# The six copies of a step's projections out of PSUM, moved from ScalarE to VectorE in a fused convolution-attention layer

### Which function is being tuned?

```python
# x: (8, 32, 32, 768); 12 heads of 64; mask: (12, 1024, 1024)
def _L0_conv_ref(x, sin, cos, mask, wq, bq, wk, bk, wv, bv, lepe_w, lepe_b, wo, bo):
    q = x @ wq.T + bq
    k = (x @ wk.T + bk) * scaling
    v = x @ wv.T + bv
    lepe = jax.lax.conv_general_dilated(v, lepe_w, window_strides=(1, 1), padding=[(2, 2), (2, 2)],
               dimension_numbers=('NHWC', 'HWIO', 'NHWC'), feature_group_count=C) + lepe_b
    qr = theta_shift(qh, sin, cos)      # x * cos + rotate_every_two(x) * sin, by head
    kr = theta_shift(kh, sin, cos)
    qk = jnp.einsum('bnld,bnmd->bnlm', qr, kr) + mask
    attn = jax.nn.softmax(qk, axis=-1)
    out = jnp.einsum('bnlm,bnmd->bnld', attn, vr)
    out = jnp.swapaxes(out, 1, 2).reshape(B, H, W, -1) + lepe
    return out @ wo.T + bo

x = x + _L0_conv_ref(_gn(x), ...)       # _gn: group norm with 32 groups
```

### Which lines change?

The six copies of each step (and of the start) are made by VectorE as a `tensor_scalar` (multiply, add) in place of ScalarE's `activation`. In VectorE's list a copy stands directly ahead of the masked minimum of the same iteration. ScalarE waits for the six copies of the step before ahead of the write of `biases`, and for its own tap products ahead of `pad`. In the last step of an image the last two copies stand around `output_sum` in VectorE's list, where they stood around `output_high` in ScalarE's.

```diff
@@ ScalarE
-            def copy_out(p, a):
-
-                act.wait_ge(s_proj, p * 6 + (a + 1))
-                n, half = a // 2, slice(a % 2 * HALF, (a % 2 + 1) * HALF)
-                nc.scalar.activation(v_sb[:, half] if n == 2 else kq[:, n, half], pj[:],
-                                     ACT.Identity, bias=biases[:, n:n + 1],
-                                     scale=(HD ** -0.5 if n == 0 else 1.0) / W_SCALE).then_inc(s_pev, 1)
...
-                own_biases(t + 1, jn)
+                act.wait_ge(s_pev, t * 6 + 6)
+                own_biases(jn)
                 for i in range(NQ + 5):
-                    for a in range(6):
-                        if i == 3 * a + 3 + late and not (last and a > 3):
-                            copy_out(t + 1, a)
...
                 if last:
-                    copy_out(t + 1, 4)
                     output_high(t, j)
-                    copy_out(t + 1, 5)
                 value_out(t + 1)
...
                 act.wait_ge(s_pev, t * 6 + 12)
+                act.wait_ge(s_mul, t * POOL_TAPS + POOL_TAPS)
                 pad(t)
@@ VectorE
+            def copy_out(p, a):
+                dve.wait_ge(s_bias, p + 1)
+                dve.wait_ge(s_proj, p * 6 + (a + 1))
+                n, half = a // 2, slice(a % 2 * HALF, (a % 2 + 1) * HALF)
+                nc.vector.tensor_scalar(v_sb[:, half] if n == 2 else kq[:, n, half], pj[:],
+                                        (HD ** -0.5 if n == 0 else 1.0) / W_SCALE, biases[:, n:n + 1],
+                                        ALU.mult, ALU.add).then_inc(s_pev, 1)
...
                         attended((i - LAG - 6) // NG)
+                    for a in range(6):
+                        if i == 3 * a + 3 + late and not (last and a > 3):
+                            copy_out(t + 1, a)
                     if i < NQ:
                         dve.wait_ge(s_s, t * NQ + (i + 1))
...
                 if last:
+                    copy_out(t + 1, 4)
                     output_sum(t, j)
+                    copy_out(t + 1, 5)
                     output_low(t, j)
```

More of the change, by code:

```diff
@@ L555, in _, with own_biases @@
             act.wait_ge(s_ready, 4)
-            def own_biases(p, jn):
+            def own_biases(jn):
                 nc.scalar.activation(biases[:], pbias[:, jn, :], ACT.Copy).then_inc(s_bias, 1)
-                act.wait_ge(s_bias, p + 1)
-            def copy_out(p, a):
-                act.wait_ge(s_proj, p * 6 + (a + 1))
-                n, half = a // 2, slice(a % 2 * HALF, (a % 2 + 1) * HALF)
-                nc.scalar.activation(v_sb[:, half] if n == 2 else kq[:, n, half], pj[:],
-                                     ACT.Identity, bias=biases[:, n:n + 1],
-                                     scale=(HD ** -0.5 if n == 0 else 1.0) / W_SCALE).then_inc(s_pev, 1)
             def rotated_high(p, n):
@@ L581, in pad @@
                                      v_sb[:].rearrange("p (r c) -> p r c", c=SIDE), ACT.Copy).then_inc(s_vpad, 1)
-            own_biases(0, 0)
-            for a in range(4):
-                copy_out(0, a)
+            own_biases(0)
             rotated_high(0, 0)
-            copy_out(0, 4)
-            copy_out(0, 5)
             rotated_high(0, 1)
@@ L836, in value_out @@
                                       ).then_inc(s_vev, 1)
+            for a in range(6):
+                copy_out(0, a)
             for n in range(2):
```

### What does the profiler show before the change?

The page is one execution under the profiler, slowest core; times in us unless marked ns, Lnnn a source line. Parts: engine busy times, 40 slices in busy tenths (PEclk is TensorE's granted clock), DMA queues, the critical chain, the costliest instruction groups (busy, mean ns, idle before and its releaser), DMA issues.

```text
span 4462.7 us, 75141 instructions
## 1 busy us (share of the span) xinstructions
PE 3906.8 (88%) x24632; PEld 2305.1 (52%) x24632; DVE 2941.2 (66%) x3300; ACT 2941.6 (66%) x3947; POOL 2221.1 (50%) x972
## 2 busy tenths in 40 slices
PE   3988898888988989898898988888898888988888
PEld 1555545555455554555545555455554555455554
DVE  4767747677477764677656766577656776477673
ACT  3777747677477774677656766577656777577673
POOL 2555535555355563555534555355553555445553
PEclk9999999999999999999999999999999999999999
DMA  7545544545445444544454454544545455354453
GB/s 265 173 153 167 173 151 149 158 165 176 144 156 163 152 162 162 160 165 154 157 168 160 152 161 155 167 159 145 175 144 171 157 158 189 124 177 145 157 189 111
DMA packets 223008, 721.89 MB, mean 162 GB/s; under 512 B 31168, under 2 KB 31424, under 8 KB 218560
## 3 DMA queue, kind: packets, MB, share of 16 engines
q1 hardware_dynamic: 213952, 684.41, 46.7%
q0 software_dynamic: 8832, 34.61, 2.0%
HBM read 555.84 MB, written 34.60 MB: 132 GB/s over the span
## 4 chain that ended last, share of the span: by engine, by line
PE 49%; issue 18%; ACT 13%; POOL 9%; DVE 7%; DVEq 1%; ACTq 0%; DMA 0%; POOLq 0%; SPq 0%
PE pj L692 14%; PE pv L744 10%; PE ps L798 8%; PE pt L735 8%; PE ps L727 6%; POOL dw_all L533 6%; ACT prob L638 4%; DVE kq L826 4%; POOL kq_swap L505 3%; ACT tap L613 3%; ACT p_turned L599 3%; ACT kq L565 1%; DVE ps L902 1%; PE pv L750 1%; PE ps L704 1%
## 5 line engine op out<-in xcount | busy, mean ns | idle before, releaser
L533 POOL TENSOR_TENSOR dw_all<-dw_all,tap 128x1024 f32<-128x1024 f32 x576 | 1434.4, 2490 | 906.2 <-ACT tap L613 897.6
L692 PE MATMUL pj<-xraw,w_sb 128*128 128x512 f16 x5292 | 1321.1, 388 | 285.9 <-ACT kq L565 199.7
L902 DVE CUSTOM_DVE_ANT_0 ps<-ps,mask_sb 128x1024 f32<-128x1024 f32 x768 | 939.4, 1223 | 431.6 <-PE ps L727 407.8
L638 ACT ACTIVATE prob<-ps,neg_max 128x1024 f32<-128x1024 f32 x768 | 858.4, 1118 | 373.5 <-DVE neg_max L902 372.3
L599 ACT ACTIVATE p_turned<-pt 128x1024 f32<-128x1024 f32 x768 | 785.0, 1022 | 417.7 <-PE pt L735 417.6
L735 PE MATMUL pt<-ident,prob 128*128 128x128 f32 x6144 | 837.3, 281 | 185.7 <-ACT p_turned L599 183.3
L865 DVE SCALAR_TENSOR_TENSOR dw<-v_pad,dw_cols,dw 128x1024 f32<-128x1024 f32 x480 | 943.2, 1965 | 1.7
L735 PEld LDWEIGHTS pt<-ident,prob 128*128 128x128 f32 x6144 | 737.3, 146 | 389.1 <-issue 282.5
L692 PEld LDWEIGHTS pj<-xraw,w_sb 128*128 128x128 f16 x5292 | 498.9, 100 | 838.8 <-ACT kq L565 237.4
L613 ACT ACTIVATE tap<-v_pad,dw_cols 128x1024 f32<-128x1024 f32 x672 | 788.2, 1173 | 0.1
L744 PE MATMUL pv<-p_turned,v_nat 128*64 128x256 f32 x6144 | 711.1, 384 | 0.0
(11 more groups left out here) (70 smaller groups left out, 2593.5 us busy)
## 6 DMA issues: line engine op xcount, KB each, us to landing
mask_sb<-mask_in SPq DMA_DIRECT2D x768, 512.0 KB, 3.3
kq_swap<-kq SPq DMA_DIRECT2D x196, 256.0 KB, 3.9
w_sb<-w_scr SPq DMA_DIRECT2D x50, 768.0 KB, 6.4
xraw<-xt_in SPq DMA_DIRECT2D x18, 1536.0 KB, 8.4
k_hihi<-kq_hi SPq DMA_DIRECT2D x196, 128.0 KB, 2.4
k_lolo<-kq_lo SPq DMA_DIRECT2D x196, 128.0 KB, 2.4
x_res<-xt_in SPq DMA_DIRECT2D x96, 256.0 KB, 2.9
out_t<-out_sb POOLq DMA_DIRECT2D x96, 256.0 KB, 3.0
```

The source lines that it names most:

```text
L533: nc.gpsimd.tensor_tensor(dw_all[:], tap[:, 0] if k == 1 else dw_all[:], dw[:] if k == DW_AT else tap[:, n % 2], ALU.add).then_inc(s_add, 1)
L638: nc.scalar.activation(prob[:, i % NPROB, :], ps[:, i % 2].rearrange("p a n -> p (a n)"), ACT.Exp, scale=-1.0, bias=neg_max[:, i:i + 1], a ...
L692: mm = nc.tensor.matmul(pj[:], w_sb[:, n, k, s, :], xn[:, k, m, h * HALF:(h + 1) * HALF], start=(y == 0), stop=(y == PER - 1))
L902: nc.vector.tensor_tensor_reduce(out=ps[:, i % 2].rearrange("p a n -> p (a n)"), in0=ps[:, i % 2].rearrange("p a n -> p (a n)"), in1=mask_ ...
```

### How fast was the old version?

| | before |
|---|---|
| time, median of 3 runs | 4463.99 us (4454.4 to 4476.3) |
| the profiled execution, time | 4464.34 us |
| its span in the profile | 4462.7 us |
| TensorE matmuls, busy | 3906.8 us (88%) |
| VectorE, busy | 2941.2 us (66%) |
| ScalarE, busy | 2941.6 us (66%) |
| GpSimd, busy | 2221.1 us (50%) |
| mean granted clock of TensorE | 0.974 of full speed |

### What did the forecast say?

TensorE, busy 88% of the span, was taken to bound the kernel. Per step 1.4 + 1.0 - 1.1 - about 0.5 (later minima) = 0.8 us gained, times 48 about 40 us: 4425 us, 4360 to 4500 for 8 in 10.

### Did it help?

New time over old: 1.0524, so slower.

| | before | after |
|---|---|---|
| time, median | 4462.55 us | 4697.22 us (4695.65 to 4701.32) |
| ratio, with 95% interval | | 1.0524 [1.0497, 1.0551] |
| span of the profiled execution | 4462.7 us | 4694.0 us |
| TensorE matmuls busy | 3906.8 us | 4008.2 us |
| VectorE busy | 2941.2 us | 3000.6 us |

What follows compares the result with a forecast made beforehand.

Steps and rivals of the forecast that it cites:

- the loss at tile 9: Iteration 9: the rotation's sum holds VectorE until 2012.56, so TensorE resumes at about 2013.3, not 2012.17; 1.1 us lost a step.
- The copy itself costs the same on VectorE: Each copy out of PSUM: 0.69 us on ScalarE, 691 ns on VectorE; some 4.1 us a step changes engines.
- At tile 3: Iteration 3: the copy can follow VectorE's tap, so TensorE loses almost none of its 1.46 us; 1.4 us gained a step.
- At tile 12: Iteration 12: most of TensorE's 1.07 us wait is saved as in iteration 3; 1.0 us gained a step.
- At tile 15: Iteration 15: a longer rotation delays the copy, but TensorE waits there for a transpose copy anyway; no term in the sum.
- The strongest way to a slower kernel: VectorE's copies delay minima by 0.7 us in three of six places, rotations hold `pj` longer; 4510 us; slower by over 0.5%: 0.25.

### Why was the prediction wrong?

The forecast was 4425 us (4360 to 4500), a gain of 40 us, by adding up TensorE's waits for the copy at each place; measured were 4697.22 us, 235 us more than before.

**The step that failed** is the loss at tile 9. It was put at 1.1 us a step, with the old durations of tap and sum, and was 4.4 us from tile 7 to tile 11; and the slower clock behind such a wait stood at nothing in the sum.

**The main cause.** VectorE operations with both inputs in SBUF (taps, rotation) are held up by GpSimd's operations: each of the 86 sums of the changed kernel that start under one ends 1.08 to 1.09 us after that one's end, though a sum alone takes 1.21 us. The change shifts VectorE against GpSimd at tile 8, so that the rotation's sum, which started 0.46 us ahead of an addition and took 1.21 us, now starts 0.29 us behind one and takes 3.35 us; and it puts the copy that frees the single projection bank behind that sum. TensorE's wait there goes from 1.77 to 4.99 us. With 13 of 14 GpSimd additions cut to 64 columns in both kernels, the same change was 55 us faster (4241.77 against 4296.66 us, one execution each) in place of 235 us slower. With only the one addition cut short under which the sum starts, the changed kernel took 4597.56 us, 2.7% more than the full kernel before in place of 5.2%. With the two copies behind the sums back on ScalarE it took 4586.97 us, also 2.7% more: the other four copies are enough to put the sum of tile 8 under the addition, in all 32 middle steps. With one copy alone on VectorE, that behind the sum, no sum was held longer and the kernel took 4580.96 us, 2.4% more.

VectorE as a whole is not held up more than before. Its taps, cosine products, sums and the low parts (`kq_lo`) that follow them are busy for 1602 us before and 1464 us after; the sums alone grow, from 218.5 to 299.7 us. What counts is which operation is held: the one in front of the copy.

Why the sum fell behind, read in one step of each kernel: the minimum of tile 8 comes 0.8 us earlier as seen from GpSimd's additions, since the cosine product ahead of it is held for less (2.03 us in place of 2.95). The tap behind the minimum is therefore held for longer (2.95 us in place of 2.13), and the sum starts 4.01 us after the minimum in place of 3.19, while the next addition starts after 3.72 us (before: 3.65). A shift of 0.8 us was enough; as a mean over the 32 middle steps it is 0.73 us. This reading of the sequence is from the timelines and was not tested; that the hold costs time is what the runs show.

**Point by point:**

- *The copy itself costs the same on VectorE, 0.69 us.* Nearly: 0.71 to 0.75 us. It reads PSUM, and neither it nor the masked minimum (1.22 us, whether GpSimd runs at its start or not) is held up.
- *At tile 3 most of a wait of 1.46 us is saved.* The wait did go, but nothing was gained. From the minimum of tile 0 to that of tile 7 the step took 26.10 us before and 26.18 after. The step got ahead of GpSimd, whose additions start late in each step, and ScalarE's tap product had to wait for one; the transpose copy behind it then held up TensorE (read from the timeline, not tested). The timeline of the changed kernel at tiles 5 and 6:
```profile
2010.28 1.18 ACT L600 ACTIVATE tap<-v_pad,dw_cols 128x1024 f32<-128x1024 f32 x1 [2.13 <-POOL dw_all L533]
...
2011.37 1.00 ACT L586 ACTIVATE p_turned<-pt 128x1024 f32<-128x1024 f32 x1
...
2012.51 1.06 PE L719 MATMUL pt<-ident,prob 128*128 128x128 f32 x8 [1.33 <-ACT p_turned L586]
```
- *At tile 12 about 1 us is saved.* The wait of 1.07 us went; between tiles 11 and 14, 0.3 us of it were left.
- *At tile 9 the rotation's sum delays the copy, a loss of 1.1 us.* The right place and the right direction, but the loss from tile 7 to tile 11 was 4.4 us. The delay was worked out with the old durations of tap and sum, as though VectorE's operations had fixed lengths. In the kernel before the tap's mean was 1965 ns although undisturbed ones take 1.28 us, and sums took either 1.21 or 3.28 us; that spread was to be read in the trace, and it says that the lengths depend on where GpSimd stands. With 13 of GpSimd's 14 additions cut short the wait at tile 9 was 0.88 us.
- *At tile 15 a later copy is hidden, since TensorE waits there for a transpose copy anyway.* Not quite: a wait of 4.94 us for the copy took the place of 3.19 us for the transpose copy and 0.74 for the copy, and the stretch from tile 14 on grew by 0.8 us.
- *The strongest way to a slower kernel was full delay of the minima, 4510 us.* Right that the rotation holds the bank longer than one step showed, far too small, and without the hold behind GpSimd and the clock.
- *Left out: TensorE's clock.* TensorE's busy time grew by 101 us with the same matmuls, 44% of the loss. Two windows of the changed kernel, the wait of tile 9 and the 5 us behind it (busy time of TensorE, its weight loads, VectorE, ScalarE and GpSimd; the granted clock; the DMA share and rate):
```profile
2026.80:2031.80 5.00, 0.02 (x1) 0.00 (x0) 5.00 (x5) 1.24 (x2) 2.57 (x1) 0.71 0.17 66
2031.80:2036.80 5.00, 4.99 (x18) 2.35 (x18) 2.74 (x4) 3.45 (x5) 1.48 (x1) 0.61 0.30 105
```
In the kernel before, the same stretch of the step shown has a clock of 1.00 throughout. As means over the 32 middle steps the clock in the 5 us behind the wait is 0.98 before and 0.64 after at tile 9, and 0.76 and 0.55 at tile 15. After the change TensorE runs at 1.2 GHz for part of the 5 us behind the gap (six matmuls in 2.74 us), so an idle time of 5 us costs over a microsecond more than itself.

Both holds are in line with the Trainium skill, SBUF — State Buffer, section "SBUF: two separate sides": the port pair that VectorE and GpSimd share is an exclusive lock, which a VectorE instruction with two SBUF inputs or a GpSimd instruction that reads SBUF takes for its whole length, whoever starts first. The traces agree in both directions: a sum of 3.35 us behind an addition, and an addition of 2.98 us in place of 2.36 behind a sum. In eight places of either kernel, though, a tap that starts 0.02 to 0.04 us ahead of an addition is the one that is held.

### What carries over to other kernels?

Where GpSimd works beside VectorE, a VectorE operation with two SBUF operands has two lengths, alone and under GpSimd, and a change that shifts the engines by less than a microsecond can swap one for the other; take both lengths from the trace before summing, and see how far the operation's start is from GpSimd's. A copy that frees a single PSUM bank for TensorE should not stand behind such operations; but moving the copy ahead of them isn't enough where TensorE also waits, through another engine, for the held result (3.9% slower than before in place of 5.2% here). A wait that is removed early in a step need not shorten it: here the time from tile 0 to tile 7 stayed at 26.1 to 26.2 us, and GpSimd seems to have been the next in line (not tested).

### What was not expected of the hardware?

- A sum has one length alone and, under GpSimd, one that is set by GpSimd's end. In the kernel before, the 50 sums that start with GpSimd idle take 1.21 to 1.23 us and the 48 that start under a GpSimd operation 3.28 to 3.30; each held one ends 1.08 to 1.09 us after GpSimd does. In the changed kernel 86 of 98 start under one. The masked minimum and the copy, which read PSUM, aren't held: 1.22 us and 0.74 us in the mean either way.
- Starting first by a hair doesn't help. In either kernel eight taps (tile 9 of the last steps) start 0.02 to 0.04 us ahead of a GpSimd addition, and all take 3.47 to 3.49 us in place of 1.28 and end 1.08 to 1.09 us after it.
- The length of a single gap did not settle whether the clock fell. In the kernel before, TensorE waits about 3.2 us at tile 15 of every middle step; over the 5 us behind it the granted clock was below 0.75 in 22 of the 32 steps and 1.00 in the other ten. Two of them, as a row of the wait and a row of the window behind it:
```profile
1886.77 1.94 PE L735 MATMUL pt<-ident,prob 128*128 128x128 f32 x8 [3.21 <-ACT p_turned L599]
1886.70:1891.70 5.00, 4.93 (x24) 3.60 (x25) 2.89 (x5) 3.50 (x6) 0.92 (x2) 0.68 0.47 105
...
1966.80 1.07 PE L735 MATMUL pt<-ident,prob 128*128 128x128 f32 x8 [3.21 <-ACT p_turned L599]
1966.80:1971.80 5.00, 5.00 (x32) 3.13 (x34) 2.82 (x5) 4.82 (x7) 1.78 (x2) 1.00 0.58 128
```
  With the two copies moved ahead of the sum it fell behind a wait of 2.38 us in 25 of 32 steps; with one copy alone on VectorE, behind 2.85 us in all 32; with one GpSimd addition cut short, behind 2.96 us in 14. What tells these cases apart was not tested.
- GpSimd's additions cost the kernel before 183 us (4296.66 us with 13 of 14 cut short, against 4479.77 on the same chip), though GpSimd is only 50% busy and TensorE 88%. This is one execution, and it holds both the held VectorE operations and the waits for GpSimd's own results; the runs don't separate them.
